# One-hots of the gate stage from digit distances on TensorE

### Which function is being tuned?

```python
xr, xc = x[row], x[col]
x_src, x_dst = xr @ W_src + b_src, xc @ W_dst + b_dst
x_edge = concat([xr, xc]) @ W_edge + b_edge
gates = softmax(concat([x_src, x_dst, x_edge]) @ W_gate + b_gate)
out = gates[:, 0:1] * x_src + gates[:, 1:2] * x_dst + gates[:, 2:3] * x_edge
return segment_sum(out, col)
```

### Which lines change?

Every edge's place in its block (clamped to -1..128) is split once, in the setup, into digits base 16; the squares and the digits go to DRAM as four bf16 rows, and two rows of ones stand beside them. The nodes' places 0..127 are split in the same way into six bf16 rows. The product of six rows of edges and six rows of nodes is the sum of the squared digit differences, which is 0 where edge and node agree and at least 1 elsewhere. In the gate stage SyncE loads four rows of a part (512 edges) into one of four slots, TensorE makes from them the distances in both orientations (one matmul of 512 columns, and four of 128), and ScalarE evicts both as Relu(1 - distance), which are the one-hots. VectorE's compare and TensorE's transposes go away in this stage. TensorE's order in a turn is now distances, logits, sums.

```diff
@@ -71,6 +71,10 @@
 EPS = 1e-5
 BANK = 512
 TURNED = 4
+DIGIT = 16
+FACTORS, EDGE_GIVEN = 6, 4
+EDGE_FACTORS = (64, 96)
+FACTOR_W = PARTS * U * P
 
 KV_TABLE = 16 * GROUPS * 2
 WEIGHTS = """L0_w1 L0_w2t L1_Wq L1_Wk L1_Wv L1_We L1_Wskip L2_Wn1t L2_Ws1t L2_Wn2t L2_Ws2t
@@ -174,6 +178,7 @@
         d_keys = scratch("d_keys", (PAIR_CHUNKS * P, PAIR))
         d_steps = [scratch(f"d_steps{k}", (STEP_PAD,), I32) for k in range(2)]
         d_reset = scratch("d_reset", (STEP_PAD, P))
+        d_factor = scratch("d_factor", (EDGE_GIVEN, STEP_PAD * P), BF16)
         d_value = scratch("d_value", (P, STEPS, D))
         d_h = scratch("d_h", (BLOCKS * P, D))
 
@@ -201,11 +206,22 @@
         address = sb("address", [P, COLS], I32)
 
 
-        step_rows = sb("step_rows", [64, STEPS], I32)
-        block_row, row0_row = (step_rows[k:k + 1, :] for k in range(2))
+        step_rows = sb("step_rows", [P, FACTOR_W // 2], I32)
+        block_row, row0_row = (step_rows[k:k + 1, 0:STEPS] for k in range(2))
         V_ROW = 32
         v_row, b_row, first_row = (step_rows[V_ROW:V_ROW + 1, k * P:k * P + VSTEPS] for k in range(3))
         parts_row = step_rows[V_ROW:V_ROW + 1, 3 * P:3 * P + VBLOCKS]
+        factor_rows = step_rows[:].bitcast(BF16)
+
+        def edge_factors(k, r):
+
+            at = EDGE_FACTORS[k]
+            return factor_rows[at:at + FACTORS, r * U * P:(r + 1) * U * P]
+        node_rows_bf = sb("node_factors", [P, P], BF16)
+
+        def node_factors(k):
+            at = EDGE_FACTORS[k]
+            return node_rows_bf[at:at + FACTORS, :]
 
         iota = sb("iota", [P, P])
         ident = sb("ident", [P, P])
@@ -279,6 +295,14 @@
         edge_i = part(rows_flat, 2 * TILES + 4 * BLOCKS + 2 * P, (2 * CHUNKS, P), I32)
         edge_f = [part(acc_flat, k * CHUNKS * P, (CHUNKS, P)) for k in range(4)]
         REL, SRC, RESET, LAST = range(4)
+        edge_digit_i = [edge_i[:, k * CHUNKS:(k + 1) * CHUNKS, :] for k in range(2)]
+        edge_factor = [part(h_flat, k * CHUNKS * P // 2, (CHUNKS, P), BF16) for k in range(EDGE_GIVEN)]
+        factors_at = EDGE_GIVEN * CHUNKS * P // 2
+        edge_digit = [part(h_flat, factors_at + k * CHUNKS * P, (CHUNKS, P)) for k in range(2)]
+        node_at = factors_at + 2 * CHUNKS * P
+        node_digit = part(h_flat, node_at, (2, P))
+        node_digit_i = part(h_flat, node_at + 2 * P, (P,), I32)
+        node_factor = part(h_flat, node_at + 3 * P, (FACTORS, P), BF16)
 
         WIDE = PAIR_CHUNKS * PAIR
         pair_dst, pair_src, pair_i = (part(h_flat, k * WIDE, (PAIR_CHUNKS, PAIR), I32) for k in range(3))
@@ -376,25 +400,15 @@
                     pool.indirect_dma_start(rows[:, r * U + u, 0:width], None, table,
                                             bass.IndirectOffsetOnAxis(sources[:, at:at + 1], 0)).then_inc(rows_in[r], 16)
 
-        def step_hot(free=lambda i, r: None):
-
-            def step(i, r):
-                free(i, r)
-                nc.vector.tensor_tensor(hot[:, r * U:(r + 1) * U, :], iota[:].unsqueeze(1).broadcast_to((P, U, P)),
-                                        rel_col[:, ds((i * PARTS + r) * U, U)].unsqueeze(2).broadcast_to((P, U, P)),
-                                        ALU.is_equal).then_inc(sem("hot_ready"), 1)
-            return step
-
 
 
 
 
         class Sums:
-            def __init__(self, order, hot0, width, first, ring, into=(acc_flat,)):
+            def __init__(self, order, width, first, ring, into=(acc_flat,)):
                 self.width, self.first, self.ring = width, first, ring
                 self.into = [by_block(flat, BLOCKS, width) for flat in into]
                 self.share = 4 if 4 * width <= BANK else 2
-                self.hot0 = hot0
                 self.done0 = order * STEPS
                 self.added0 = order * (STEPS + TURN)
 
@@ -413,7 +427,7 @@
 
             def hot_made(self, pe, i, r):
 
-                pe.wait_ge(sem("hot_ready"), self.hot0 + i * PARTS + r + 1)
+                pe.wait_ge(sem("gate_copied"), 2 * (i * PARTS + r) + 2)
 
             def step_pe(self, pe, message, arrived):
                 def step(i, r):
@@ -454,8 +468,8 @@
 
         ATT_PASS, GATE_PASS = 0, 1
         TAIL_HOT0 = ALL_PARTS
-        ATT_HOT0, GATE_HOT0 = 0, ALL_PARTS + SUM_LAG // 2
-        gate_sums = Sums(1, GATE_HOT0, GATE_W, 4, 2, (acc_flat, h_flat))
+        ATT_HOT0 = 0
+        gate_sums = Sums(1, GATE_W, 4, 2, (acc_flat, h_flat))
 
         ASKED = "pairs_counted pair_tops blocks_begun pairs_ready keys_ready node_rows node_ends v_counts v_starts v_cols".split()
         ANSWERED = "pairs_summed blocks_counted pair_cols node_rows_summed v_summed v_starts_wide v_cols_wide".split()
@@ -1771,6 +1785,15 @@
             pool.wait_ge(sem("g_out"), p_gate.out0 + p_gate.number(GROUPS, 0))
             gathers(pool, GATE_PASS, tab_gate, GATE_ROW, src_col, lambda n: pool.wait_ge(sem("gate_msg"), n + 1))
 
+        def gate_sp(sp):
+            def load(i, r):
+                n = i * PARTS + r
+                wait(sp, sem("gate_turned"), n - PARTS + 1)
+                sp.dma_start(edge_factors(0, r)[0:EDGE_GIVEN, :], d_factor[:, ds(n * (U * P), U * P)]).then_inc(attr_in[r], 16)
+            sp.wait_ge(sem("factors_made"), 2)
+            sp.wait_ge(sem("factors_out"), 16 * (EDGE_GIVEN + len(EDGE_FACTORS)))
+            edge_loop(sp, [(0, load)])
+
         def gate_act(act):
             def exp(i, r):
                 act.wait_ge(sem("gate_in"), i * PARTS + r + 1)
@@ -1780,7 +1803,10 @@
                 n = i * PARTS + r
                 act.wait_ge(sem("gate_turned"), n + 1)
                 wait(act, sem("gate_logits"), n - RING2 + 1)
-                nc.scalar.activation(hot_t[:, r % RING2], banks(0), ACT.Copy).then_inc(sem("gate_copied"), 1)
+                nc.scalar.activation(hot_t[:, r % RING2], banks(0), ACT.Relu, bias=1.0, scale=-1.0).then_inc(sem("gate_copied"), 1)
+                if not isinstance(i, int) or i:
+                    act.wait_ge(sem("win_done"), gate_sums.done0 + U * ((i - 1) * PARTS + r + 1))
+                nc.scalar.activation(hot[:, r * U:(r + 1) * U, :], banks(1), ACT.Relu, bias=1.0, scale=-1.0).then_inc(sem("gate_copied"), 1)
 
             def scale(i, r):
                 act.wait_ge(sem("gates_ready"), i * PARTS + r + 1)
@@ -1798,17 +1824,19 @@
         def gate_pe(pe):
             def turn(i, r):
                 n = i * PARTS + r
-                pe.wait_ge(sem("hot_ready"), GATE_HOT0 + n + 1)
-                wait(pe, sem("gate_copied"), n)
+                pe.wait_ge(attr_in[r], 16 * U * TURNS + 16 * (i + 1))
+                wait(pe, sem("gate_copied"), 2 * n)
+                nc.tensor.matmul(banks(0), node_factors(0), edge_factors(0, r), start=True, stop=True)
                 for u in range(U):
-                    last = nc.tensor.transpose(banks(0)[:, u * P:(u + 1) * P], hot[:, r * U + u, :], ident[:])
+                    last = nc.tensor.matmul(banks(1)[:, u * P:(u + 1) * P], edge_factors(0, r)[:, u * P:(u + 1) * P], node_factors(0),
+                                            start=True, stop=True)
                 last.then_inc(sem("gate_turned"), 1)
 
             def logits(i, r):
 
                 n = i * PARTS + r
                 blocks = registers(PE, block_row, n * U, U, BLOCKS - 1)
-                pe.wait_ge(sem("gate_copied"), n + 1)
+                pe.wait_ge(sem("gate_copied"), 2 * n + 1)
                 wait(pe, sem("gate_in"), n - RING2 + 1)
                 pe.sem_inc(sem("turn"), 1)
                 for u in range(U):
@@ -1819,7 +1847,7 @@
             def arrived(i, r):
                 pe.wait_ge(sem("gate_msg"), i * PARTS + r + 1)
             sums = gate_sums.step_pe(pe, lambda r, u: msg_gate[:, r * U + u, :], arrived)
-            edge_loop(pe, [(1, logits), (3, sums), (0, turn)])
+            edge_loop(pe, [(0, turn), (1, logits), (3, sums)])
 
         def gate_dve(dve, chain):
             def logits(i, r):
@@ -1856,13 +1884,9 @@
             for flat in (acc_flat, h_flat):
                 nc.vector.memset(flat[:, BLOCKS * D:BLOCKS * GATE_W], 0.0).then_inc(sem("gate_zeroed"), 1)
             dve.wait_ge(sem("gate_zeroed"), 2 * GROUPS + 2)
-            def hot_free(i, r):
-
-                if not isinstance(i, int) or i:
-                    dve.wait_ge(sem("win_done"), gate_sums.done0 + U * ((i - 1) * PARTS + r + 1))
             chain.after(nc.vector.memset(msg_gate[:, :, GATE_W - 1:GATE_W], 0.0))
             gate_sums.start(dve)
-            edge_loop(dve, [(2, logits), (3, message), (2, gates), (0, step_hot(hot_free)), (4, gate_sums.step_add(dve))])
+            edge_loop(dve, [(2, logits), (3, message), (2, gates), (4, gate_sums.step_add(dve))])
             gate_sums.end(dve)
 
             sums, sums2 = by_block(acc_flat, BLOCKS, GATE_W), by_block(h_flat, BLOCKS, GATE_W)
@@ -1975,7 +1999,7 @@
                     sp.dma_start(table.rearrange("(c p) -> p c", p=P), step_i[:, 1 + k, :]).then_inc(sem("tables_out"), 16)
```

(31 more changed lines are left out.)

### Where does the old version spend its time?

How to read it: one execution, slowest core, us unless ns; L and a number is a source line. 1 busy time by engine, 2 the same in 40 slices (tenths; PEclk the granted TensorE clock), 3 DMA queues, 4 the chain that set the end, 5 groups by cost and what they waited for, 6 DMA issues and landing times.

```text
span 5283.7 us, 91765 instructions
## 1 busy us (share of the span) xinstructions
PE 3774.4 (71%) x23858; PEld 2911.8 (55%) x23859; DVE 3063.3 (58%) x9512; ACT 1342.2 (25%) x3571; POOL 2645.7 (50%) x2583
## 2 busy tenths in 40 slices
PE   1000299779998767877786449999998777777774
PEld 1000156446667666766675336666666767666663
DVE  7889621131115678999898761123114677676677
ACT  0002100010002235655463340001002243333333
POOL 7777777740001677777775300000000577777776
PEclk6555599989998889999998779999999765666666
DMA  9982155446563777877787215554554333333332
GB/s 368 370 287 88 36 183 174 139 136 193 190 192 103 210 214 222 261 224 226 221 263 206 75 65 192 191 192 147 191 191 129 98 102 102 99 101 101 100 101 78
DMA packets 537347, 892.87 MB, mean 169 GB/s; under 512 B 92523, under 2 KB 392141, under 8 KB 530911
## 3 DMA queue, kind: packets, MB, share of 16 engines
q1 hardware_dynamic: 420894, 611.37, 36.0%
q0 software_dynamic: 106912, 224.30, 16.1%
q10 hardware_dynamic: 9376, 55.32, 2.9%
HBM read 732.14 MB, written 158.57 MB: 169 GB/s over the span
## 4 chain that ended last, share of the span: by engine, by line
POOL 35%; PE 35%; issue 15%; DVE 7%; DMA 5%; ACT 1%; DVEq 0%; SPq 0%; ACTq 0%; POOLq 0%
PE ps L819 23%; POOL work L376 15%; POOL d_adj L494 11%; POOL work L1289 8%; DMA d_adj<-logits,address 4%; PE ps L1010 2%; PE ps L1417 1%; PE ps L826 1%; PE ps L1404 1%; PE ps L1406 1%; POOL hw L2045 1%; DMA work<-tab_kv,src_col 1%; PE ps L1452 1%; PE ps L1391 1%; DVE acc L1461 1%
## 5 line engine op out<-in xcount | busy, mean ns | idle before, releaser
L376 POOL DMA_INDIRECT work<-tab_gate,src_col x832 | 843.2, 1013 | 1399.9 <-DMA tab_gate<-logits 1131.8
L1289 POOL DMA_INDIRECT work<-tab_kv,src_col x832 | 851.5, 1023 | 894.2 <-PE ps L1010 564.3
L819 PE MATMUL ps<-hw 128*128 128x384 bf16 x5096 | 862.4, 330 | 76.7 <-DVE hw L798 35.0
L494 POOL DMA_INDIRECT d_adj<-logits,address x782 | 795.9, 1018 | 238.3 <-issue 227.0
L819 PE MATMUL ps<-hw,work 128*128 128x384 bf16 x5096 | 848.2, 327 | 19.7 <-DMA work<-d_adj 18.6
L864 DVE TENSOR_TENSOR work<-work,ps 128x128 f32 (+1 forms) x208 | 59.9, 288 | 1355.0 <-ACT work L851 1347.8
L819 PEld LDWEIGHTS ps<-hw 128*128 128x128 bf16 x5096 | 501.7, 99 | 409.9 <-DMA hw<-d_adj 52.3
L819 PEld LDWEIGHTS ps<-hw,work 128*128 128x128 bf16 x5096 | 499.2, 98 | 341.3 <-issue 16.2
L851 ACT ACTIVATE work<-ps 128x128 f32 x208 | 57.7, 278 | 1750.0 <-PE ps L819 1750.0
L1815 PE MATMUL ps<-logits,work 128*128 x1664 | 315.2, 313 | 212.6 <-ACT work L1783 166.7
L1815 PEld LDWEIGHTS ps<-logits,work 128*128 128x128 f32 x1664 | 298.1, 269 | 288.5 <-issue 288.5
(11 more groups left out here) (419 smaller groups left out, 6248.4 us busy)
## 6 DMA issues: line engine op xcount, KB each, us to landing
hw<-d_adj SPq DMA_DIRECT2D x104, 800.0 KB
work<-d_adj SPq DMA_DIRECT2D x104, 800.0 KB
d_adj<-acc SPq DMA_DIRECT2D x52, 1568.0 KB, 21.6
hw<-d_adj SPq DMA_DIRECT2D x104, 768.0 KB
work<-d_adj SPq DMA_DIRECT2D x104, 768.0 KB
work<-attr_dram SPq DMA_DIRECT2D x832, 64.0 KB
d_value<-work SPq DMA_DIRECT2D x208, 256.0 KB
hw<-d_keys ACTq DMA_DIRECT2D x49, 1024.0 KB, 8.3
```

Of the source, the lines that this page charges most:

```text
L376: pool.indirect_dma_start(rows[:, r * U + u, 0:width], None, table, bass.IndirectOffsetOnAxis(sources[:, at:at + 1], 0)).then_inc(rows_in[ ...
L494: pool.indirect_dma_start(d_adj, bass.IndirectOffsetOnAxis(address[:, tile:tile + 1], 0), counts[:, tile:tile + 1], None).then_inc(adj_out ...
L819: last = nc.tensor.matmul(at, adj_half[2 * s + hf][:, k, :], xs[:, b, :], start=b == 0, stop=b == BLOCKS - 1)
L1289: pool.indirect_dma_start(rows[:, r * U + at % U, 0:KV], None, tab_kv, bass.IndirectOffsetOnAxis(src_col[:, at:at + 1], 0)).then_inc(rows_ ...
```

### How fast was the old version?

| what | value |
|---|---|
| time, median of 3 runs | 5278.42 us (5277.6 to 5280.28) |
| the profiled execution: its time, its span | 5285.47 us, 5283.7 us |
| busy in the span: PE, DVE, ACT, POOL | 71%, 58%, 25%, 50% |
| gathers of the gate stage (L376), POOL | 832, busy 843.2 us, mean 1013 ns |
| compares of the gate stage (L383), DVE, 4100 to 5200 us | 205, busy 146.3 us, mean 714 ns |
| transposes (L1804), PE, same stretch | 816, busy 197.1 us, mean 389 ns |
| evictions of the turned one-hots (L1783), ACT, same stretch | 204, busy 121.8 us, mean 597 ns |
| message products (L1853), DVE, same stretch | 808, busy 228.8 us, mean 344 ns |
| one table operation of the setup (L2226), DVE, 128x896 | 1.09 us |
| the store of `d_reset`, issue to landing | 3.0 us |
| chain that ended last: POOL, PE, issue, DVE | 35%, 35%, 15%, 7% |

### What was expected?

GpSimd's 832 back-to-back gathers were taken to set the gate stage's pace. From 5278 us: -45 (compare gone), -3 (stage start), +4 (setup) gave 5234 us, range 5212 to 5274; faster 0.80, same 0.13, slower 0.07.

### Did it help?

Change in run time: -0.81%.

| | before | after |
|---|---|---|
| time, median | 5279.35 us (5277.6 to 5285.49) | 5233.21 us (5232.19 to 5234.51) |
| ratio, 95% interval | | 0.9919 [0.9906, 0.9932] |
| the profiled execution: its time, its span | 5285.47, 5283.7 us | 5232.19, 5230.4 us |
| gate stage, first to last gather | 1110.3 us | 1059.9 us |

The kernel became 46 us faster. (The profiled execution of before was 6 us above its median, so the two spans lie 53 us apart.)

A forecast was written before the change was run, and what follows sets the result against it.

The forecast's parts named there:

- TensorE's, VectorE's and ScalarE's shorter work: Gate stage: four transposes off TensorE, the 0.71 us compare off VectorE, a second 0.60 us eviction for ScalarE; claimed off the path.
- the length of a gather: Gate stage, GpSimd: mean 1013 ns against median 947 ns, 55 us excess, about 85% beside compares; removing the compare gives -45 us.
- 3 us for the start of the stage: Start of the gate stage, where TensorE leads for a few parts: the change may give 3 us.
- 4 us for the setup: Front of the program: some 20 more VectorE operations and stores, first dense product about 18 us later, mostly slack: +4 us.
- comes near 5 us per part: Gate stage: TensorE, VectorE and ScalarE each stay well below 5 us per part, against GpSimd's 5.34 us for four gathers.
- the strongest way to the other side: Gate stage: message products fall onto the gathers, excess stays, first product's delay shows in full: 5290 us; slower overall given 0.07.

### Why was the prediction right, and where its reasoning was not?

The main cause of the measured gain of 46 us (5279.35 to 5233.21 us) is that GpSimd's indirect gathers are no longer held by VectorE's compare, the operation that made the one-hots. The 832 gathers of the gate stage run back to back; their busy time fell from 843.2 to 796.8 us, by 46.4 us, and the stage from 1110.3 to 1059.9 us. Before, 108 gathers beside a compare were 46.6 us longer in all than at the median of 0.947 us; after, none.

- *The prediction said that TensorE's, VectorE's and ScalarE's shorter work lies off the path, and that what counts is the length of a gather: 45 us.* Right in mechanism and size, and shown by a run: with one operand of the compare moved from SBUF to PSUM, and nothing else changed in the kernel before, the mean gather fell from 1013 to 957 ns, the stage by 45 us and the time by 36 us. The other 10 us of the change are not taken apart; its stage is 5 us shorter still. With four short compares instead of a long one the time fell by 23 us.
- The compare holds a gather only with both its inputs in SBUF. The Trainium skill, page "SBUF — State Buffer", section "Who interferes with whom", says that a VectorE operation with two SBUF inputs contends with GpSimd instructions that read SBUF, and that issue order decides who blocks; the traces agree: a gather that started 0.05 us behind the compare took 1.46 us, and 0.95 us where the compare read PSUM. The same section infers that such an operation does not stall the descriptor work of a DMA; the gathers measured here, whose row numbers (`src_col`) GpSimd takes from SBUF, were held all the same, and which part of their work waited is not shown. Two SBUF inputs are not the only way: the first gather of the stage took 1.42 us after the change, 0.06 us behind a VectorE copy with one input.
- *It gave 3 us for the start of the stage.* The waits for messages fell by 4.7 us, from 16.3 to 11.6; with only the compare's operand moved they were 20.4 us, so no run shows this term apart from what executions differ by.
- *It charged 4 us for the setup.* The first dense product did begin 20 us later, against 18 forecast, but TensorE's work behind its load of the adjacency matrix did not (1145.45 to 1145.20 us), since GpSimd's scatter and that load set its time: 0 us.
- *It said that none of the three engines TensorE, VectorE and ScalarE comes near 5 us per part.* This is the step that was wrong, though the time was not. After the change TensorE's turn is 4.8 us of work in a period of 5.1 us: the granted clock fell from 0.63 to 0.50 of full speed, all of the stage at the lower level, and one product of the sums takes 445 ns instead of 387. Nothing in the prediction had asked what the clock would do, or what the order of the queue is worth; that the turn still came out no longer than four gathers was luck.
- *It named as the strongest way to the other side that the message products would fall onto the gathers instead.* They did not (8.5 us before, 9.2 after). The real risk was the order: the changed kernel with TensorE's old order (logits, sums, distances) took 5402.45 us, 116 us more than the kernel before on the same chip (5286.11 us). TensorE's wait for ScalarE's eviction, 0.9 us, stands in its turn there as it did in the kernel before, but its work grew from about 4.0 to 4.8 us a part (estimates from busy time and number of gathers in 400 us), and in the part read work and wait came to 5.74 us. The kernel before with the new order alone took 5403.25 us, 123 us more than the kernel before beside it, because transposes at the head of the queue wait for VectorE's compare. The digits and the order are each a loss of over 110 us without the other. The old pair, transposes and old order, let the gathers run back to back as well (16.3 us of waits); the two mixed pairs do not.

What a held gather goes with can be read from the traces: how far behind the compare's start it begins. In the kernel before, the 108 held gathers started 0.045 to 0.53 us behind the compare's start, and each ended 0.81 to 0.82 us behind its end, wherever it had started. Another 66 started only 0.02 to 0.041 us behind it and were not held; there the compare was the longer one, 0.74 to 0.77 us instead of 0.69. (Five that started in the compare's last 0.14 us were not lengthened either.) One of the 66 (start, us, engine, line):

```profile
4605.08 0.76 DVE L383 TENSOR_TENSOR work<-iota,rels 128x512 f32<-128x512 f32 x1
4605.11 0.95 POOL L376 DMA_INDIRECT work<-tab_gate,src_col  x1 [0.30 <-issue]
```

With the compare put back into the changed kernel, 195 gathers started 0.06 to 0.11 us behind it and all were held (5336.51 us); in the kernel before with the new order alone, the gathers started 0.28 us ahead of it and none was. What stays open is what sets this phase in each kernel.

### What carries over to other kernels?

Where GpSimd issues indirect DMAs back to back, take the excess of their mean over their median, times their number (55 us here), and look in the timeline at what runs on VectorE where one is long; the longest alone tells nothing (1467 ns before, 1418 after). If it is an operation with two SBUF inputs, moving one input to PSUM is a small edit (36 of the 46 us here). Before work in an engine's queue is reordered or made in another way, write down the circle of one turn, engine by engine, at the lower clock; what was off the path can close a circle that is longer than the pace.

### What was not expected of the hardware?

A few nanoseconds in the start of a gather behind the compare go with 0.95 or 1.46 us of length: in the kernel before, every gather that started 0.020 to 0.041 us behind it was short, and those at 0.045 us were long.

TensorE's records show it busy for 380.9 of 400 us after the change, and the granted clock was 0.50 throughout; before it was busy for 305.9 us at 0.63. So being busy by the records does not go with a higher clock here. Each product of the sums became slower, 387 to 445 ns. What lowered the clock is not shown: it was 0.50 with the digits in either order and with transposes in the new order, and 0.63 to 0.65 in the same 400 us only with transposes in the old one.
